# Second attention of a two-layer block: keys and queries of two batches in one product

### What is the reference?

```python
def _L1_xattn_ref(x, latents, ln_m_g, ln_m_b, ln_l_g, ln_l_b, Wq, Wkv, Wout):   # x: context 77x128, latents: 128x128 a batch
    x = layer_norm(x, ln_m_g, ln_m_b)
    lat = layer_norm(latents, ln_l_g, ln_l_b)
    q = lat @ Wq                                    # 16 heads of 64
    kv_input = jnp.concatenate([x, lat], axis=1)    # 205 rows
    k, v = jnp.split(kv_input @ Wkv, 2, axis=-1)
    dots = jnp.einsum('bhid,bhjd->bhij', q, k) * 64 ** -0.5
    attn = jax.nn.softmax(dots, axis=-1)
    out = jnp.einsum('bhij,bhjd->bhid', attn, v)
    return out.transpose(0, 2, 1, 3).reshape(b, m, 1024) @ Wout
```

### What does the change do?

Keys and queries of two batches are made by one product each: the moving operand holds both batches side by side (2 x 206 columns for keys, 2 x 128 for queries). A unit (one pair of heads, two batches) is made in each stretch, five units ahead of its use; each unit has its own high and low copy, with a ninth place so that a new pair does not overwrite the first unit. The queries are now three split fp32r products, with a split weight made in the preparation stage. The context and rows are prepared three batches ahead instead of one, and the prologue prepares three batches and five units. Turned probabilities use two banks instead of three; keys get bank 2 for themselves, values share bank 1 and queries bank 0 with them. On ScalarE the first half of the outputs is copied at the head of stretch 0 instead of in its middle.

```diff
-                nc.scalar.activation(T["wq"][:, 4 * k:4 * k + 4, :], ..., ACT.Copy, scale=64 ** -0.5)
+                nc.scalar.activation(T["wq"][0][:, 4 * k:4 * k + 4, :], ..., ACT.Copy,
+                                     scale=64 ** -0.5).then_inc(wq_hi, 1)
...
+            for k in range(2):
+                dve.wait_ge(wq_hi, k + 1)
+                nc.vector.scalar_tensor_tensor(T["wq"][1][:, 4 * k:4 * k + 4, :], ..., 64 ** -0.5,
+                                               T["wq"][0][...].bitcast(F32), ALU.mult, ALU.subtract)
...
-        QUERIES, ROWS, NUM, SCORES = bank[0], bank[1], bank[3], (bank[4:6], bank[6:8])
-        KEYS = (bank[2], bank[1], bank[0], bank[1])
-        VALUES = (bank[2], bank[2], bank[2], bank[1])
-        TURNED = (bank[1], bank[2], bank[0], bank[2])
+        QUERIES, ROWS = bank[0][:, 0:256], bank[0][:, 256:256 + J]
+        KEYS, VALUES = bank[2][:, 0:2 * W], bank[1]
+        TURNED = (bank[1], bank[0])
+        FIRST = 5
...
 ScalarE, step:
+                late, n, t = batch(-1), batch(0), batch(3)
                 for d in range(4):
-                    if d == 2 and late is not None:
-                        keep_outputs(late, 1)
+                    if d in (0, 2) and late is not None:
+                        keep_outputs(late, d // 2)
...
                     if n is not None:
                         exponential(n, 2 * d)
-                    if d == 3 and t is not None:
-                        high_queries(t, 0)
-                        high_keys(t, 0)
-                    if d < 3 and n is not None:
-                        high_keys(n, d + 1)
-                    if d == 0 and late is not None:
-                        keep_outputs(late, 0)
+                        if unit(n, k, d):
+                            high_keys(*unit(n, k, d), KEYS)
+                            if d == 1 and t is not None:
+                                act.wait_ge(turned, t + 1)
+                            high_queries(*unit(n, k, d), QUERIES)
...
 TensorE:
-                for i in range(4):
-                    mm = pe.matmul(QUERIES[:, i * P:(i + 1) * P], T["wq"][:, 4 * c + i, :], kv[:, p, 0:P], start=True, stop=True)
-                mm.then_inc(q_done, 1)
...
-                for i in range(2):
-                    c = 2 * d + i
-                    mm = three_products(pe, two(KEYS[d])[:, i, 0:W], (T["wk"][0][:, c, :], T["wk"][1][:, c, :]),
-                                        (kv_hi[:, p, :], kv_lo[:, p, :]), True, True)
-                mm.then_inc(k_done, 1)
+            def queries(c, odd, to):
+                three_products(pe, to, (T["wq"][0][:, c, :], T["wq"][1][:, c, :]),
+                               (kv_hi[:, odd, :, 0:P], kv_lo[:, odd, :, 0:P]), True, True).then_inc(q_done, 1)
+
+            def keys(c, odd, to):
+                three_products(pe, to, (T["wk"][0][:, c, :], T["wk"][1][:, c, :]),
+                               (kv_hi[:, odd, :, :], kv_lo[:, odd, :, :]), True, True).then_inc(k_done, 1)
...
 TensorE, step, after the turned probabilities of the stretch:
+                    if following:
+                        u, c, odd = following
+                        pe.wait_ge(k_lo_ready, u)
+                        if c == 0:
+                            pe.wait_ge(kv_lo_ready, n + 4)
+                        keys(c, odd, KEYS)
+                        if d < 2:
+                            kept(pe, n - 1, 5 + 2 * d)
+                        else:
+                            kept(pe, n, 2 * d - 3)
+                        queries(c, odd, QUERIES)
...
                     if n is not None:
-                        values(n, d, p)
+                        values(n, k, d)         # waits for the VectorE copy of the even turned block of this stretch
...
 prologue:
-            turn_rows(0)
-            queries(0, 0, 0)
-            keys(0, 0, 0)
-            pipelined_wide(pe, NB, step)
+            for t in range(3):
+                turn_rows(t, FIRST_ROWS[t])
...
+            for c in range(FIRST):
...
+                keys(c, 0, FIRST_KEYS[c])
...
+                queries(c, 0, FIRST_QUERIES[c])
...
+            pipelined_by_four(pe, NB, 1, step)
```

More of the change, by code:

```diff
@@ L181, in prepare_weights @@
         wk_hi = core.sem("key_weights_hi_done")
+        wq_hi = core.sem("query_weights_hi_done")
         block = stack.enter_context(nc.Block())
@@ L193, in _ @@
                 act.wait_ge(qk_turned, k + 3)
-                nc.scalar.activation(T["wq"][:, 4 * k:4 * k + 4, :], bank[2 + k][:, :].rearrange("p (j c) -> p j c", j=4), ACT.Copy, scale=64 ** -0.5)
+                nc.scalar.activation(T["wq"][0][:, 4 * k:4 * k + 4, :], bank[2 + k][:, :].rearrange("p (j c) -> p j c", j=4), ACT.Copy,
+                                     scale=64 ** -0.5).then_inc(wq_hi, 1)
         @block.tensor
@@ L215, in _ @@
                                         T["wk"][0][:, 4 * k:4 * k + 4, :].bitcast(F32), ALU.subtract)
+            for k in range(2):
+                dve.wait_ge(wq_hi, k + 1)
+                nc.vector.scalar_tensor_tensor(T["wq"][1][:, 4 * k:4 * k + 4, :], bank[2 + k][:, :].rearrange("p (j c) -> p j c", j=4), 64 ** -0.5,
+                                               T["wq"][0][:, 4 * k:4 * k + 4, :].bitcast(F32), ALU.mult, ALU.subtract)
 def load_first(nc, dram, T, bank):
@@ L1217, in attention1 @@
         kv = core.sb("a1_kv", [P, 2, 256], F32)
[L1218 to L1223, removed]
+        kv_hi = core.sb("a1_kv_hi", [P, 2, 2, W], F32R)
+        kv_lo = core.sb("a1_kv_lo", [P, 2, 2, W], F32R)
+        q_hi = core.sb("a1_q_hi", [P, 9, 2, P], F32R)
+        q_lo = core.sb("a1_q_lo", [P, 9, 2, P], F32R)
+        k_hi = core.sb("a1_k_hi", [P, 9, 2, W], F32R)
+        k_lo = core.sb("a1_k_lo", [P, 9, 2, W], F32R)
         v = core.sb("a1_v", [P, 2, 16, 64], F32)
@@ L1260, in attention1 @@
         parked = core.sem("a1_parked")
-        QUERIES, ROWS, NUM, SCORES = bank[0], bank[1], bank[3], (bank[4:6], bank[6:8])
-        KEYS = (bank[2], bank[1], bank[0], bank[1])
-        VALUES = (bank[2], bank[2], bank[2], bank[1])
-        TURNED = (bank[1], bank[2], bank[0], bank[2])
+        NUM, SCORES = bank[3], (bank[4:6], bank[6:8])
+        QUERIES, ROWS = bank[0][:, 0:256], bank[0][:, 256:256 + J]
+        KEYS, VALUES = bank[2][:, 0:2 * W], bank[1]
+        TURNED = (bank[1], bank[0])
+        FIRST = 5
+        FIRST_ROWS = (bank[3][:, 0:J], bank[4][:, 0:J], bank[5][:, 0:J])
+        FIRST_KEYS = tuple(bank[k][:, 0:2 * W] for k in (2, 6, 7, 1, 2))
+        FIRST_QUERIES = tuple(bank[k][:, 0:256] for k in (0, 3, 4, 5, 0))
         Y = NUM[:, 0:P]
@@ L1272, in kept, with unit, place, last_use @@
             wait(eng, kept_by_act if s in BY_ACT else kept_by_dve, len(mine) * m + mine.index(s) + 1)
+        def unit(n, k, d):
+            u, ahead = 4 * n + FIRST + d, 4 * k + FIRST + d
+            if isinstance(u, int) and u >= 4 * NB:
+                return None
+            return u, ahead % 8, ahead // 8 % 2
+        def place(c, odd):
+            return 8 if c == 0 and odd else c
+        def last_use(u, c):
+            return u - c - 3 + c // 2 if c else u - 11
         def two(at):
@@ L1311, in scale, with step @@
                                         rden[:, 2 * s:2 * s + 2].unsqueeze(2).to_broadcast([P, 2, J]), ALU.mult).then_inc(scaled, 1)
-            def step(late, n, t, p):
+            def step(batch, k):
+                n = batch(0)
                 if n is not None:
@@ L1316, in step @@
                         scale(n, s)
-            pipelined_wide(pool, NB, step)
+            pipelined_by_four(pool, NB, 1, step)
         @block.vector
@@ L1338, in keep_probs @@
                 wait(dve, av_done, 8 * m + s - 3)
-                nc.vector.tensor_copy(turnedP[:, s % 4, :, :, :], TURNED[s % 4][:, :].rearrange("p (k h t) -> p k h t", k=2, h=2)).then_inc(kept_by_dve, 1)
+                nc.vector.tensor_copy(turnedP[:, s % 4, :, :, :], TURNED[s % 2][:, :].rearrange("p (k h t) -> p k h t", k=2, h=2)).then_inc(kept_by_dve, 1)
             def normal_rows(t, p):
@@ L1348, in normal_rows, with scale_rows @@
                                         ALU.subtract, ALU.mult).then_inc(cn_ready, 1)
-            def scale_rows(t, p):
+            def scale_rows(t, p, source):
                 dve.wait_ge(turned, t + 1)
-                wait(dve, q_done, 2 * (t - 1))
                 wait(dve, kv_hi_ready, t - 1)
@@ L1355, in scale_rows, with low_rows @@
                 for k, (at, length) in enumerate(BLOCKS):
-                    nc.vector.tensor_scalar(kv[:, p, at:at + length], ROWS[:, at:at + length], T["ln_cols"][:, 2 * k:2 * k + 1],
+                    nc.vector.tensor_scalar(kv[:, p, at:at + length], source[:, at:at + length], T["ln_cols"][:, 2 * k:2 * k + 1],
                                             T["ln_cols"][:, 2 * k + 1:2 * k + 2], ALU.mult, ALU.add).then_inc(kv_ready, 1)
-            def low_rows(t, p):
+            def low_rows(t, pair, p):
```

(186 more changed lines are left out.)

### Where does the old version spend its time?

The page is one execution under the profiler, slowest core; times in us unless marked ns, Lnnn a source line. Parts: engine busy times, 40 slices in busy tenths (PEclk is TensorE's granted clock), DMA queues, the critical chain, the costliest instruction groups (busy, mean ns, idle before and its releaser), DMA issues. The chain is left out here.

```text
span 2402.0 us, 64642 instructions
## 1 busy us (share of the span) xinstructions
PE 2181.4 (91%) x20325; PEld 1804.9 (75%) x20325; DVE 1753.8 (73%) x4323; ACT 1543.4 (64%) x4428; POOL 787.4 (33%) x877
## 2 busy tenths in 40 slices
PE   4999998999979999999999999999999999687707
PEld 2666667788858888888888888888888888565407
DVE  6888887788756666666666667666667666487896
ACT  3777775333237777777777777777777777446955
POOL 4999990000013333333333333333333333330000
PEclk9999995899989999999999999999999999899958
DMA  4321110000000000000000000000000000000004
GB/s 121 87 60 46 46 36 1 1 0 0 0 3 7 5 4 5 5 5 5 4 5 5 5 5 4 5 5 5 5 5 4 5 5 5 3 0 0 0 0 140
DMA packets 83850, 39.36 MB, mean 16 GB/s; under 512 B 16035, under 2 KB 83494, under 8 KB 83798
## 3 DMA queue, kind: packets, MB, share of 16 engines
q1 hardware_dynamic: 83504, 38.66, 5.9%
q10 hardware_dynamic: 294, 0.07, 0.0%
HBM read 30.31 MB, written 8.39 MB: 16 GB/s over the span
## 5 line engine op out<-in xcount | busy, mean ns | idle before, releaser
L1310 POOL TENSOR_TENSOR a_probs<-a_probs,a_rden 128x410 f32<-128x410 f32 x512 | 445.4, 870 | 928.6 <-DVE a_rden L1333 928.6
L1434 ACT ACTIVATE a_probs<-bank,a_negmax 128x205 f32<-128x205 f32 x1024 | 436.9, 437 | 50.2 <-DVE a_negmax L1327 47.1
L1327 DVE TENSOR_REDUCE a_negmax<-bank 128x2 f32<-128x410 f32 x512 | 274.3, 576 | 150.5 <-PE bank L1518 150.4
L1442 ACT COPY a_turned_probs<-bank 128x512 f32<-128x512 f32 x256 | 150.0, 586 | 276.1 <-PE bank L1527 275.9
L1543 PE MATMUL bank<-a_turned_probs,a_v 128*64 128x128 f32 (+1 forms) x4096 | 281.6, 278 | 1.6 <-DVE a_turned_probs L1339 0.8
L1527 PE MATMUL bank<-ident,a_probs 128*128 128x128 f32 (+1 forms) x2048 | 280.2, 280 | 0.0
L1543 PEld LDWEIGHTS bank<-a_turned_probs,a_v 128*64 128x64 f32 (+1 forms) x4096 | 219.8, 136 | 66.8 <-issue 50.0
L1527 PEld LDWEIGHTS bank<-ident,a_probs 128*128 128x128 f32 (+1 forms) x2048 | 221.1, 144 | 27.3 <-issue 0.3
L1434 ACT ACTIVATION_READ_ACCUMULATOR a_probs<-bank,a_negmax 128x1 f32 x1024 | 211.9, 207 | 0.0
L1333 DVE RECIPROCAL a_rden<-a_den 128x2 f32<-128x2 f32 x512 | 84.3, 165 | 150.0 <-ACT a_probs L1434 141.4
L1374 DVE TENSOR_TENSOR a_k_lo<-bank,a_k_hi 128x412 fp32r<-128x412 f32 x256 | 149.6, 584 | 53.6 <-ACT a_k_hi L1467 53.6
(11 more groups left out here) (311 smaller groups left out, 5668.3 us busy)
## 6 DMA issues: line engine op xcount, KB each, us to landing
a_ctx<-in_ctx SPq DMA_DIRECT2D x128, 38.5 KB
a_ctx_by_row<-in_ctx SPq DMA_DIRECT2D x128, 38.5 KB
x<-in_x SPq DMA_DIRECT2D x8, 512.0 KB, 7.4
x_parked<-x SPq DMA_DIRECT2D x64, 64.0 KB, 1.6
x<-x_parked SPq DMA_DIRECT2D x16, 256.0 KB, 2.9
out_x<-x SPq DMA_DIRECT2D x16, 256.0 KB, 2.4
a_mask<-in_mask SPq DMA_DIRECT2D x16, 154.0 KB, 2.5
a_ctx_by_row<-in_ctx SPq DMA_DIRECT2D x64, 26.0 KB
```

Source lines behind the costliest of these rows:

```text
L1310: nc.gpsimd.tensor_tensor(probs[:, s % 4, :, :], probs[:, s % 4, :, :], rden[:, 2 * s:2 * s + 2].unsqueeze(2).to_broadcast([P, 2, J]), ALU ...
L1327: nc.vector.tensor_reduce(negmax[:, 2 * d:2 * d + 2, e], two(SCORES[d % 2][e])[:, :, 0:J], AX.X, ALU.max, negate=True).then_inc(max_done, 1)
L1434: x = nc.scalar.activation(probs[:, s % 4, e, :], two(SCORES[s // 2 % 2][e])[:, s % 2, 0:J], ACT.Exp, bias=negmax[:, s, e:e + 1], accum_ou ...
L1442: nc.scalar.copy(turnedP[:, s % 4, :, :, :], TURNED[s % 4][:, :].rearrange("p (k h t) -> p k h t", k=2, h=2)).then_inc(kept_by_act, 1)
```

### What were the times without the change?

| | |
|---|---|
| median of 3 runs | 2402.21 us (2398.81 to 2404.77) |
| profiled execution, its own time | 2403.8 us |
| its span | 2402.0 us |
| TensorE products, busy | 2181.4 us (91%) |
| VectorE busy | 1753.8 us (73%) |
| ScalarE busy | 1543.4 us (64%) |
| GpSimd busy | 787.4 us (33%) |

### What was predicted before the run?

TensorE was taken to bound the second attention, provided the copies keep up. From 2402 us, 46 saved, 10 of short waits and 5 of preparation added gave 2371 us, range 2350 to 2397.

### Did it help?

The edit hardly moved the run time (-0.41%).

| | before | after |
|---|---|---|
| median, us | 2402.8 (6 runs) | 2392.76 (6 runs) |
| lowest to highest | 2398.81 to 2406.16 | 2391.76 to 2394.08 |
| ratio | | 0.9959 (95% interval 0.9949 to 0.9969) |
| profiled execution, its own time and span | 2403.8, 2402.0 | 2392.58, 2390.4 |

A forecast was written before the change was run, and what follows sets the result against it.

The forecast's parts named there:

- 46 us saved: Second attention: wider key products save 0.34 us a batch, split query products 0.38; together 0.72, 46 us over 64 batches.
- 10 us of short waits: Second attention: queries wait for ScalarE's copy, values for VectorE's, in banks with less turning room; 0.15 us a batch.
- 5 us of preparation: Prologue prepares three batches and five units instead of one; less what last stretches skip, with weight split, some 5 us.
- TensorE bounds the stage: Middle of the second attention: TensorE is busy 594.73 of 600 us, VectorE 412.73, ScalarE 432.89.
- A product of 412 columns: Key products: a straight line between 206 columns (0.112 us) and 512 (0.237) puts 412 at 0.196 us, 256 at 0.132.
- strongest way to a slower kernel: Shared banks chain copy to product: about 0.3 us wait in each of 256 stretches, 77 us, giving 2438; slower overall 0.11.
- so what shortens TensorE's list shortens the stage as long as the copies behind it keep up: Second attention: a shorter TensorE list was to shorten the stage if copies keep up; 0.72 us a batch.
- 0.6 us output copy at the head of stretch 0: ScalarE, stretch 0: idle 1.29 us before its copy of the turned block, so the 0.6 us output copy fits there.

### Why the gain was a third of the forecast

**The main cause of the small gain:** the change makes ordinary batches 0.85 us shorter (21.35 to 20.50), 53.6 us over the 63 distances, and gives back 41.8 us at 13 jumps of a loop whose body grew from two batches to four. The rest, start and end of the stage and what follows, is about 0. The measured gain is 10 us. With the lists of VectorE and ScalarE written out instead of looped, and the change otherwise whole, the kernel took 2336.1 us, 56.6 us less; the long batches were gone.

The time, 2392.8 us, lies inside the forecast range of 2350 to 2397 us, but that is luck. The forecast summed 46 us saved, 10 us of short waits and 5 us of preparation to a gain of 31 us. The runs show 53.6 us saved, about 0 for the other two, and 41.8 us of jumps, for which the sum had no term.

Point by point:

- "TensorE bounds the stage": right in ordinary batches, which got 0.85 us shorter where its products cost 0.80 less; not at the jumps, where it waits 1.6 to 1.9 us for copies.
- A product of 412 columns was put at 0.196 us and one of 256 at 0.132, from a line through 206 and 512 columns. Measured 0.18 to 0.19, and 0.12. Keys and queries were to save 0.72 us a batch; they save (0.74 - 0.64) x 4 and 1.96 - 0.39 x 4, 0.40 each, 0.80 in all. The mechanism was right here and the size a tenth low.
- 0.15 us a batch for waits on the shared banks: over an ordinary batch nothing was lost on balance, as it got 0.85 us shorter and the products account for 0.80. The forecast's strongest way to a slower kernel, a wait of 0.3 us in each stretch, did not happen. A small wait exists in stretch 1 (0.21 us for VectorE's copy of the turned block). With VectorE's list written out it is gone and an ordinary batch takes 20.28 us instead of 20.50. In its loop VectorE runs 76 instructions a batch, written out 51; the difference is register instructions and the branch. That they are what makes this copy late is likely but not shown. Nor was the kernel before run with written-out lists, so it is open how much of this 0.22 us it would gain too.
- 5 us for the prologue and the weight split: the first output copy of the stage is 1.7 us later, its first and last batches gain 1.4 us less in all than ordinary ones, and what follows the last copy takes 3 us less. Together that is about 0.
- The failed step is "so what shortens TensorE's list shortens the stage as long as the copies behind it keep up". It took the engines of these copies by their busy time (412.73 and 432.89 of 600 us) and by their place in a batch. It had no term for the loop itself. The diff replaces a body of two batches by one of four, and nothing in the sum asked what happens between two turns. At each jump VectorE starts 2.0 to 2.3 us late and ScalarE stands 1.3 to 1.6 us, so the copies do not keep up there. Where the clock held, the two batches at the jump took 2.05 to 2.34 us more than two ordinary ones (4 of 13); where the clock then fell to its lower level, 3.3 to 5.1. An estimate from these: some 28 us of the 41.8 are the stalls and some 14 the clock behind them.
- The 0.6 us output copy at the head of stretch 0 was said to fit in ScalarE's idle time: right, and this move is worth more than was seen. With the copy back in the middle of the stretch, TensorE waits about 0.6 us for it in a batch (61 times, 35.1 us) and the kernel took 2442.7 us.

**What stalls the jump.** Shown: it goes with jumps (13, and 6 with eight batches in the body), not with data; with body length in a kernel that has nothing of the change (six batches in the body of the kernel before: 9 stalls in 9 jumps, 2442.5 us against 2404.5); and with code being loaded in the loop (141 packets on one queue against 4). The Trainium skill, "Runtime: NRT & Kernel Launch", section "Instruction fetch mechanics", says that instructions come in blocks, that only two are held, and that a taken branch to a block outside them must wait for a DMA. The packets and the stalls agree with it. Not settled is where the limit lies. VectorE's body of 304 instructions and ScalarE's of 357 stall at each jump of the changed kernel. In the kernel before with four batches in the body, bodies of 280 and 331 did not stall once in the profiled run, though TensorE, with 1,829, did once. Its executions spread over 59 us, and only the fastest has a trace. As 331 passes on one engine and 304 does not on the other, one common length is not the whole answer. Whether the place where the body falls among the blocks is the rest of it was not tried.

### What carries over to other kernels?

When a change lengthens the period of a loop (two batches by parity, now four), count the body of every engine's list, not only TensorE's, with its waits and register instructions, and look at the instruction packets in the loop before and after. A periodic long iteration with "issue" as releaser on several engines at once is the mark of it; writing out the lists of the engines that stall took 57 us off here. And when stretches get shorter, what was just in time before (a copy that empties a bank) becomes a wait: move it first.

### What was not expected of the hardware?

- A jump back made VectorE 2.0 to 2.3 us late and ScalarE stand 1.3 to 1.6 us with bodies of 304 and 357 instructions, and TensorE 2.7 to 3.3 us with 2,741. Bodies of 144, 169 and 918 cost nothing visible.
- TensorE stood twice in quick succession at every jump (for 0.65 and 0.98 us at the one shown). At nine of the 13 the clock then fell to its lower level, and the stall of about 2.1 us became 3.3 or more; at four it held after idle spells of the same size (0.65 and 0.93 us at one of them).
- Straight code of 51 instructions a batch on VectorE and 75 on ScalarE, for all 64 batches, was loaded without one visible stall, at 63 packets for both together against 141 with the loop.
